# Three negations on ScalarE moved to earlier half steps in a two-level Strassen matmul chain

**Trace summary.** One profiled execution on the slowest core, in us unless ns is written; L12 is line 12 of the kernel. 1 busy time (PEld: TensorE's weight loads), 2 busy tenths in 40 slices (PEclk: granted clock), 3 DMA queues, 4 the chain that ended last, 5 costly groups with the idle time before them and its releaser, 6 DMA issues.

```text
span 2174.2 us, 23245 instructions
## 1 busy us (share of the span) xinstructions
PE 2147.9 (99%) x9428; PEld 1774.8 (82%) x9428; DVE 1778.1 (82%) x1344; ACT 1112.3 (51%) x1113; POOL 174.9 (8%) x227
## 2 busy tenths in 40 slices
PE   9899999999999999999999999999999999999999
PEld 7778888888888888888887888888888888788887
DVE  7578789889877988988886798889888778888987
ACT  5544564464754445544575445556536544345442
POOL 0100101100000000000011011010101101101100
PEclk9999999999999999999999999999999999999999
DMA  7967997997874758674799699886958889989873
GB/s 285 292 236 238 307 284 214 297 331 222 277 248 171 237 179 265 174 208 159 227 298 325 245 276 321 262 214 194 258 192 249 289 247 291 301 240 228 219 191 78
DMA packets 74410, 531.07 MB, mean 244 GB/s; under 512 B 8512, under 2 KB 8512, under 8 KB 10048
## 3 DMA queue, kind: packets, MB, share of 16 engines
q0 software_dynamic: 32112, 233.85, 45.6%
q1 hardware_dynamic: 41040, 294.14, 34.5%
q10 hardware_dynamic: 1152, 1.60, 0.2%
HBM read 370.17 MB, written 159.38 MB: 244 GB/s over the span
## 4 chain that ended last, share of the span: by engine, by line
PE 89%; DMA 4%; DVE 3%; issue 2%; ACT 0%; SPq 0%; POOL 0%; DVEq 0%; POOLq 0%; ACTq 0%
PE ps L805 44%; PE ps L822 15%; PE ps L823 15%; PE ps L824 15%; DMA f_sum<-a_raw 3%; DMA w_raw<-w_enc 1%; DVE w_lo L642 1%; DVE a_lo L634 1%; DMA a_raw<-f_raw 1%; DVE quarter L726 0%; DMA a_raw<-f_sum 0%; DVE a_raw L680 0%; DVE a_raw L678 0%; ACT a_raw L599 0%; DVE w_raw L694 0%
## 5 line engine op out<-in xcount | busy, mean ns | idle before, releaser
L554 ACT ACTIVATE a_hi<-a_raw 128x1024 fp32r<-128x1024 f32 x390 | 412.8, 1059 | 767.7 <-PE ps L805 391.1
L634 DVE TENSOR_TENSOR a_lo<-a_raw,a_hi 128x1024 fp32r<-128x1024 f32 x390 | 475.3, 1219 | 297.2 <-ACT a_hi L554 297.0
L822 PE MATMUL ps<-a_hi,w_hi 128*128 128x512 f32 x1560 | 608.0, 390 | 5.6 <-DVE w_lo L642 5.5
L823 PE MATMUL ps<-a_lo,w_hi 128*128 128x512 f32 x1560 | 607.6, 389 | 0.0
L824 PE MATMUL ps<-a_hi,w_lo 128*128 128x512 f32 x1560 | 607.5, 389 | 0.0
L642 DVE TENSOR_TENSOR w_lo<-w_raw,w_hi 128x1024 fp32r<-128x1024 f32 x390 | 475.0, 1218 | 27.4 <-ACT w_hi L557 27.4
L557 ACT ACTIVATE w_hi<-w_raw 128x1024 fp32r<-128x1024 f32 x390 | 408.4, 1047 | 154.9 <-DVE w_raw L701 63.6
L726 DVE TENSOR_TENSOR quarter<-ps,quarter 128x1024 f32<-128x1024 f32 x326 | 387.0, 1216 | 39.2 <-PE ps L824 39.2
L805 PE MATMUL ps<-a_hi,w_hi 128*128 128x512 f32 x1560 | 388.1, 391 | 15.8 <-issue 15.8
L805 PE MATMUL ps<-a_lo,w_hi 128*128 128x512 f32 x1560 | 386.5, 390 | 0.0
L805 PE MATMUL ps<-a_hi,w_lo 128*128 128x512 f32 x1560 | 385.3, 389 | 0.0
(11 more groups left out here) (37 smaller groups left out, 715.1 us busy)
## 6 DMA issues: line engine op xcount, KB each, us to landing
w_raw<-w_dec SPq DMA_DIRECT2D x40, 1024.0 KB, 14.3
w_raw<-w_enc SPq DMA_DIRECT2D x39, 1024.0 KB, 13.1
w_raw<-w_enc POOLq DMA_DIRECT2D x32, 1024.0 KB, 11.8
w_sum<-w_raw POOLq DMA_DIRECT2D x32, 1024.0 KB, 16.1
w_raw<-w_sum SPq DMA_DIRECT2D x32, 1024.0 KB, 10.2
f_raw<-quarter SPq DMA_DIRECT2D x32, 1024.0 KB, 13.2
a_raw<-f_raw SPq DMA_DIRECT2D x32, 1024.0 KB, 9.6
a_raw<-f_raw POOLq DMA_DIRECT2D x32, 1024.0 KB, 13.3
```

What stands on the lines that cost most here:

```text
L554: act.activation(a_hi[:, r, :], slot(0, u, A_OF[pos])[:, cols], ACT.Copy).then_inc(a_hi_made, 1)
L634: dve.tensor_tensor(a_lo[:, r, :], slot(0, u, A_OF[pos])[:, cols], a_hi[:, r, :].bitcast(f32), ALU.subtract).then_inc(a_split, 1)
L822: pe.matmul(bank, w_hi[:, r, w], a_hi[:, r, x], start=False, stop=False, skip_group_check=True)
L823: pe.matmul(bank, w_hi[:, r, w], a_lo[:, r, x], start=False, stop=False, skip_group_check=True)
```

**Old kernel.**

| | before |
|---|---|
| median of 3 runs | 2176.08 us |
| profiled execution, its own time | 2176.03 us |
| its span | 2174.2 us |
| PE busy | 2147.9 us (99%) |
| DVE busy | 1778.1 us (82%) |
| ACT busy | 1112.3 us (51%) |
| mean DMA rate | 244 GB/s |
| PE's idle time before L805, first 200 us | 13.5 us in 2 places, longest 10.6 us |
| DMA to landing, add_term (L470), first 130 us | 9.3 / 21.4 / 34.0 us (min, median, max) of 8 |

**Reference program.**

```python
# x: (2048, 2, 1024) f32; F = 4096
f = relu(einsum('bld,ldf->bf', x, W_enc) + b_enc)    # 2048x2048 @ 2048x4096
x_hat = einsum('bf,lfd->bld', f, W_dec) + b_dec      # 2048x4096 @ 4096x2048
```

**Change tried.** The first three negations for `u` = 1 come at other half steps: x's block 11 at 2 instead of 5 (end of step 1 instead of the middle of step 3), W's block 11 at 4 instead of 6 (end of step 2 instead of the end of step 3), W's block 12 at 5 instead of 7 (middle of step 3 instead of the middle of step 4). Their order among themselves, the issue order on GpSimd and SyncE and all later negations stay.

```diff
 NEG_AT = {(0, "11"): (-1, 2), (1, "11"): (-1, 3), (1, "12"): (-1, 4), (0, "21"): (-1, 7),
           (0, "12"): (-1, 8), (1, "22"): (-1, 9), (0, "22"): (-1, 10), (1, "21"): (-1, 11)}
 
-NEG_ORDER = sorted(((u + NEG_AT[side, b][0]) * 2 * POSITIONS + NEG_AT[side, b][1] + 3 * (u == 1 and NEG_AT[side, b][1] < 5), list(NEG_AT).index((side, b)), u, side, b)
+NEG_ORDER = sorted(((u + NEG_AT[side, b][0]) * 2 * POSITIONS + NEG_AT[side, b][1] + (u == 1 and 2 < NEG_AT[side, b][1] < 5), list(NEG_AT).index((side, b)), u, side, b)
                    for u in range(OUTERS) for side, b in NEG_AT if recipe(u, side)[1][1])
```

**Estimate beforehand.** The prediction took TensorE to bound the kernel, except near the start. 7 us from the stall plus 1 us from slow matmuls minus 0.5 us gave 7.5 us off, 2168.6 us, range 2164 to 2174.5.

**Outcome.** New time over old: 0.9952, so close to no change.

The changed kernel takes 2165.68 us (median of 6 runs, 2164.34 to 2166.51), against 2176.31 us for the kernel before in the same session (median of 6). The ratio is 0.9952, 95% interval 0.9942 to 0.9963: 10.6 us faster. The prediction was 2168.6 us, range 2164 to 2174.5.

What follows compares the result with a forecast made beforehand.

Steps and rivals of the forecast that it cites:

- The cause: At the 10.62 us stall in the second outer product: full DMA engines set it; filling their empty stretch shortens it.
- Who brings it: Before 40 us: x's negation moves about 4.8 us of DMA work earlier, W's first negation some 2 us more.
- The size of the shift: 6 to 8 us of transfers move earlier; the full queue ends about 7 us earlier, stall near 3.6 us.
- The slow matmuls: The 24 matmuls behind the stall lose 2.2 us to the lower clock; half, 1 us, was expected back.
- The costs set against it: Some 0.5 us lost if x's load lands late and the high part at 31.64 us slips.
- The high parts of the fourth product: On ScalarE: W's negations delay these high parts by 2 to 4 us, which has slack.
- The slower side: ScalarE blocks on x's load until 34 us; third product starts 3 to 4 us later: 2180 us; slower at chance 0.06.

**Why the prediction was right, and where its size was off.**

- **The cause.** GpSimd issues eight loads that add to a block (accumulating loads), each behind a negation on ScalarE, and TensorE stalled near 102 us until the eighth had landed. The forecast was that the DMA engines, not TensorE or ScalarE, set that stall, and that filling the stretch in which they were empty would shorten it. That held, and it is the main cause of the 10.6 us. From 32 to 40 us the engines were busy for a share of 0.03 before and 0.90 after; the block of the eighth accumulating load was there at 101.4 us in place of 111.5 us, though it was issued 2.1 us later (79.46 us, 77.35 us before); and the stall fell from 10.62 us to 0.62 us. With all three negations early but GpSimd's first accumulating load held until 41.1 us, the kernel took 2176.01 us, the time of before (2176.11 us). With the negations where they were and three plain loads of SyncE moved behind that landing, it took 2167.74 us.
- **Who brings it.** The forecast gave x's negation the main part (4.8 us of DMA work) and W's first some 2 us more, as if they added. They don't: with x's alone moved up the kernel took 2175.77 us, with W's two alone 2176.56 us. With x's alone the idle time only moves, from 36 to 40 us to 44 to 48 us (share 0.09), because the next accumulating load still waits for W's negation. With W's alone the queue starts as late as before (40.98 us, 39.56 us before), since its first load waits for x. This step of the forecast missed: it counted what enters the empty stretch and not whether the queue behind it stays fed.
- **The size of the shift.** The forecast was a landing about 7 us earlier, with 6 to 8 us of transfers moved into the empty stretch. The transfers were sized right, the landing came 10.1 us earlier: this is the term that was too small. About 7 us is the idle time filled (0.03 to 0.90 of 8 us), another 1 us is the share of 40 to 60 us, 0.95 before and 1.00 after. The remaining 2 us go with about 1.05 MB less moved between 32 us and the landing (19.8 MB against 20.8 MB), some 2.4 us at 428 GB/s. The traces show which bytes: 0.84 MB of them are on SyncE's queue (7.66 MB against 8.50 MB), the plain loads for the third outer product. They were issued at 82.58 us instead of 80.47 us, and part of them moved only behind the landing, now that it came earlier: by 111.4 us that queue had moved 8.49 MB. The forecast took the work ahead of the landing as fixed. No run changed this alone, so its 2 us are read from the traces and not tested.
- **The slow matmuls.** The forecast gave back half of the 2.2 us lost to the lower clock. Some 2.0 us came back, since the stall is almost gone: the 24 matmuls behind it take 5.69 us and run at a granted clock of 1.00 after; before, it was 0.50 (the lower level, 1.2 GHz) from 108 to 116 us, over the end of the stall and the first 8 of them. For a stall of 3.6 us, as forecast, half was too much: with the three plain loads held back, TensorE stood still for 3.28 us, and the 24 matmuls took 7.30 us, 1.86 us more than 5.44.
- **The costs set against it.** The high part at 31.64 us was said to slip by up to 0.5 us; it came at 31.40 us, as x's negation ended at 31.28 us. The high parts of the fourth product, forecast 2 to 4 us late, came 1.0 to 1.6 us later (42.11 us for 41.10 us, 37.01 us for 35.45 us) and had their slack, as forecast: TensorE began that product at 47.35 us, 47.44 us before.
- **What was not foreseen.** A wait of 1.73 us of TensorE on the low part of W, behind the stall. VectorE makes it after a sum that waits for a store of x's sums, issued at 80.00 us and landed 26.18 us later in the same full queue. So 10.0 us came off the stall and some 2.0 us off the slow matmuls, and this wait took 1.7 us back. Counted from the start of the fourth product to the start of the product after the one that stalled (78.11 us before, 68.13 us after) it is 10.0 us in all, where the forecast had 7 + 1 - 0.5 = 7.5 us.
- **The slower side.** The forecast's way to a slower kernel was that x's block lands only at 34 us, with the last initial loads, and TensorE's third product starts late. The block had landed at 29.37 us, when ScalarE began to negate it, and the third product began at 33.50 us (33.74 us before).

**What to carry to other kernels.**

Where many transfers share full DMA engines, look for a stretch in which the engines are idle although their inputs are ready, and ask which small instruction on another engine holds the queue back. Moving one such link pays nothing if the next still waits; add up the engines' busy time ahead of the transfer that is waited for, and see whether the idle time goes away or only moves. Transfers on another queue that aren't needed yet are part of the same sum, and holding back three of them was worth nearly as much here (8.4 us) as the three early negations (10.6 us). The two together weren't tried.

**What was not expected of the hardware.**

- The DMA engines show two rates at a full share: 426 to 430 GB/s with plain copies, and 215 to 217 GB/s with accumulating loads, 180 GB/s from 36 to 40 us of the changed kernel, where nothing but the first two of them was under way. It isn't the queue: on GpSimd's own queue, with only stores left in it (104 to 112 us after), 3.20 MB moved in 94.6% of the engines' time, some 420 GB/s. So an accumulating load counts as two blocks or a little more.
- The time lost to the lower clock doesn't follow how long TensorE stood still, once it stood for some 3 us: the 24 matmuls took 7.66 us behind 10.62 us, 7.88 us behind 11.27 us, 8.41 us behind 10.39 us, 7.99 us behind 10.76 us, and 7.30 us behind 3.28 us, against 5.44 us behind no stall or, after the change, 5.69 us behind 0.62 us. Near 33 us, they took 7.33 us behind 2.89 us before and 8.58 us behind 3.58 us after.
- Near 33 us, TensorE's third product ran at a granted clock of 0.60 and 0.54 after (0.85 and 0.72 before). The early negations aren't needed for it: with W's alone moved up it was 0.53 and 0.62, and there the clock was down from 33 us on, while ScalarE did nothing new until 35.06 us. What differs is when TensorE ended its second product (30.86 us before, 29.93 us after, 29.65 us with W's alone), and so how long it stood still; why it ended earlier isn't shown. It cost nothing: the product's second chunk, which had waited 0.85 us for VectorE before, began at 41.91 us in both.
